# Moving the routing of a mixture of experts behind the attention core's last row scores, and reordering the attention's preparation

**Trace summary.** One profiled execution on the slowest core, in us unless ns is written; L12 is line 12 of the kernel. 1 busy time (PEld: TensorE's weight loads), 2 busy tenths in 40 slices (PEclk: granted clock), 3 DMA queues, 4 the chain that ended last, 5 costly groups with the idle time before them and its releaser, 6 DMA issues. The chain is left out here.

```text
span 2828.6 us, 37778 instructions
## 1 busy us (share of the span) xinstructions
PE 2285.4 (81%) x12282; PEld 1088.8 (38%) x12282; DVE 2241.5 (79%) x4736; ACT 1587.5 (56%) x2440; POOL 1450.9 (51%) x1156
## 2 busy tenths in 40 slices
PE   3699999736994598898888988776699999844995
PEld 2133333434883233333333333233133333333884
DVE  5699999354876399999999999946599999354875
ACT  4177777503663565656646656424277777602663
POOL 5133332173443189889988998854112222263443
PEclk9599999857997699999999999997599999956998
DMA  2333432015763155555555555520200000014774
GB/s 70 102 117 111 142 128 86 18 51 188 236 226 135 44 181 179 175 186 173 176 184 178 183 181 174 179 82 19 79 20 28 24 26 20 2 42 168 234 231 171
DMA packets 126644, 349.91 MB, mean 124 GB/s; under 512 B 33072, under 2 KB 42480, under 8 KB 119536
## 3 DMA queue, kind: packets, MB, share of 16 engines
q1 hardware_dynamic: 115216, 324.14, 34.3%
q0 software_dynamic: 9984, 20.99, 2.0%
q10 hardware_dynamic: 1248, 2.36, 0.3%
HBM read 284.24 MB, written 63.18 MB: 123 GB/s over the span
## 5 line engine op out<-in xcount | busy, mean ns | idle before, releaser
L1809 POOL TENSOR_TENSOR ms_hc<-ms_hs,ms_Cs 128x1024 f32<-128x1024 f32 x256 | 620.1, 2442 | 61.6 <-DVE ms_hs L1775 31.3
L1527 PE MATMUL ms_psY<-ms_hc,identf 128*128 128x512 f32 x1024 | 509.9, 622 | 37.7 <-POOL ms_hc L1809 37.2
L1775 DVE TENSOR_TENSOR_SCAN ms_hs<-ms_dA,ms_psB 128x1024 f32<-128x1024 f32 x208 | 475.5, 2286 | 8.2 <-ACT ms_dA L1691 1.0
L694 ACT ACTIVATE f0c_probs<-f0c_ps 128x512 f32<-128x512 f32 x576 | 309.0, 600 | 128.1 <-PE f0c_ps L609 125.5
L694 ACT ACTIVATE f1c_probs<-f1c_ps 128x512 f32<-128x512 f32 x576 | 309.0, 600 | 113.7 <-PE f1c_ps L609 111.0
L1691 ACT ACTIVATE ms_dA<-ms_delta,ms_negA 128x1024 f32<-128x1024 f32 x208 | 235.0, 1141 | 131.2 <-DVE ms_hs L1775 131.1
L1527 PEld LDWEIGHTS ms_psY<-ms_hc,identf 128*128 128x128 f32 x1024 | 195.0, 197 | 249.3 <-issue 149.2
L1769 DVE TENSOR_TENSOR ms_psB<-ms_psB,ms_du 128x1024 f32<-128x1024 f32 x208 | 252.1, 1212 | 3.5 <-PE ms_psB L1517 2.5
L592 PE MATMUL f1c_ps<-f_KS,f_QS 48*128 48x512 bf16 (+3 forms) x768 | 216.6, 348 | 24.5 <-PEq L1947 19.0
L592 PE MATMUL f0c_ps<-f_KS,f_QS 48*128 48x512 bf16 (+3 forms) x768 | 216.2, 348 | 23.2 <-PEq L1947 18.0
L715 DVE CUSTOM_DVE_ANT_0 f1c_masked<-f1c_ps,f1c_cmask 128x384 f32<-128x384 f32 (+3 forms) x512 | 215.4, 487 | 3.1 <-PE f1c_ps L592 1.4
(11 more groups left out here) (425 smaller groups left out, 4511.7 us busy)
## 6 DMA issues: line engine op xcount, KB each, us to landing
ms_Cs<-c_rows SPq DMA_DIRECT2D x256, 512.0 KB, 4.4
f_experts<-expert_parts SPq DMA_DIRECT2D x46, 1536.0 KB, 7.2
ms_Bs<-c_rows SPq DMA_DIRECT2D x48, 512.0 KB, 3.8
token_rows<-f0c_zero SPq DMA_DIRECT2D x64, 272.0 KB
f_tokens<-token_rows SPq DMA_DIRECT2D x46, 272.0 KB, 2.9
expert_parts<-f0c_parts SPq DMA_DIRECT2D x8, 1536.0 KB, 7.6
f_QS<-q_parts SPq DMA_DIRECT2D x128, 48.0 KB
f_QS<-q_parts SPq DMA_DIRECT2D x192, 32.0 KB
```

What stands on the lines that cost most here:

```text
L694: act.activation(probs[:, hu, f % 3, 0:w], ps2[n % 3][:, 0:w], ACT.Exp, scale=DK ** -0.5).then_inc(s_ex, 1)
L1527: ins = pe.matmul(psY[:, hf], net.identf[:, :], hc[k % HCR][:, hf], start=(n == 0), stop=(n == NS - 1), skip_group_check=True)
L1775: dve.tensor_tensor_scan(hs[k % HSR][:, way], decay[:, way], fed[:, way], 0.0, ALU.mult, ALU.add).then_inc(s_sc, 1)
L1809: pool.tensor_tensor(hc[k % HCR][:, :], hs[k % HSR][:, :], Cs[k % CR][:, :], ALU.mult).then_inc(s_hc, 1)
```

**Old kernel.**

| what | value |
|---|---|
| measured median of three | 2835.15 us (2831.33 to 2835.3) |
| the profiled execution's own time | 2830.4 us |
| span of its trace | 2828.6 us |
| TensorE (matmul) busy | 2285.4 us, 81% |
| VectorE busy | 2241.5 us, 79% |
| ScalarE busy | 1587.5 us, 56% |
| GpSimd busy | 1450.9 us, 51% |

**Reference program.**

```python
def ffn(x):                                # x: (4, 1024, 128)
    h = x + attention(rms_norm(x, norm1_w))
    return h + moe(rms_norm(h, norm2_w))
def attention(x):                          # 16 heads of 8, 4 groups, causal
    xr = rope(x); Q, K, V = xr @ Wq, xr @ Wk, xr @ Wv
    return (softmax(Q @ K.T / sqrt(8) + mask) @ V) @ Wo
def moe(x):                                # 8 experts, the best 2 for each token
    topv, topi = top_k(x @ router_w + router_b, 2)
    comb = sum_k softmax(topv)[k] * one_hot(topi[k])
    return sum_e comb[e] * (((x @ W2 + b2) * silu(x @ W1 + b1)) @ W3 + b3)
x = x + 0.5 * ffn(layernorm(x))
x = x + mamba_block(layernorm(x))
x = x + 0.5 * ffn(layernorm(x))
```

**Modification.** In the core, the steps of the routing are put into slots by a table: batches 0, 1 and 2 start 0, 22 and 44 slots behind the last row score and batch 3 starts 84 behind it, in the two rounds of slots that follow the last unit's. The steps use the row scores' three banks in turn, and ScalarE or VectorE empties each. The sends of batches 0 to 2 are issued from the core's GpSimd program. `attn_out` keeps the sends of batch 3 and the list of tiles. The rows of `token_rows` are cleared in four lumps of 16 stores, and no longer four stores in each unit.

In the preparation the last product of the rotation goes from GpSimd to VectorE, statistics and normed rows are made two batches ahead, each batch has its own scales, and the residual rows of batches 0 and 3 are written by VectorE.

The diff, cut to its core; the steps' bodies that it leaves out are those of the old `attn_out`, on halves of a batch and on the shared banks.

```diff
 def attn_prep(nc, net, pre):
...
-                dve.wait_ge(s_yr, b + 1)
+                ch.link(dve.tensor_tensor(rb[:, :, half:D], y[:, :, 1::2], tab[:, 3, :, :], ALU.mult))
...
+            def residual(b):
+                k = b
+                dve.wait_ge(s_pow, b + 1)
+                for i in range(TB):
+                    ins = dve.tensor_scalar(net.U[:, b * TB + i, :], net.X[:, b * TB + i, :], scale[:, k, 0, i:i + 1],
+                                            bias[:, k, 0, i:i + 1], ALU.mult, ALU.add)
...
             x_stats(0)
             tables()
+            x_stats(1)
             for b in range(NB):
-                if b + 1 < NB:
-                    x_stats(b + 1)
                 rope(b)
-                if b:
+                if b == 0:
+                    residual(b)
+                else:
                     rest(b - 1)
+                if b + 2 < NB:
+                    x_stats(b + 2)
+            residual(NB - 1)
             rest(NB - 1)
...
-            product(0)
             scales(1)
...
-                product(b)
-                if b + 1 < NB:
-                    scales(b + 1)
-                low(b - 1)
-            low(NB - 1)
+            for b in range(NB):
+                if b + 2 < NB:
+                    scales(b + 2)
+                low(b)
...
             normed(0)
+            normed(1)
...
-                if b + 1 < NB:
-                    normed(b + 1)
                 if b:
                     mid(b - 1)
                 high(b)
-                residual(b)
+                if b + 2 < NB:
+                    normed(b + 2)
+                if b in (1, 2):
+                    residual(b)
...
 def attn_core(nc, net, pre, prepare):
...
+        AT = {("A", 0): 0, ("A", 1): 1, ("H", 0): 4, ("H", 1): 5, ("power",): 8, ("normed", 0): 10, ("normed", 1): 11,
+              ("Y", 0): 13, ("Y", 1): 14, ("L",): 17, ("ranks",): 18, ("picks",): 19, ("exp",): 19, ("R",): 21}
+        SINCE = (0, 22, 44, 84)
...
+        def sends(u, f):
+
+            if u == NUNIT - 1 and f >= 4:
+                return [(0, f - 4)]
+            late = {(NUNIT, 0): [(0, i) for i in range(NF - 4, TB)], (NUNIT, 1): [(1, i) for i in range(TB)],
+                    (NUNIT + 1, NF - 1): [(2, i) for i in range(TB)]}
+            return late.get((u, f), [])
...
+            def send(b, i):
+                if i == 0:
+                    pool.wait_ge(s_ix, b + 1)
+                    if prepare and b == 0:
+                        pool.wait_ge(s_zst, 16 * 2 * NPAIR)
+                for k in range(2):
+                    home = bass.IndirectOffsetOnAxis(ap=idx[:, b, k, i:i + 1], axis=0)
+                    pool.indirect_dma_start(out=net.arena[:, :], out_offset=home, in_=y[:, b, i, :],
+                                            in_offset=None).then_inc(net.s_ar[b % 2], 16)
+
             split_maxima(0)
-            for u in range(NUNIT):
+            for u in range(NROUND):
                 for f in range(NF):
+                    for b, i in sends(u, f):
+                        send(b, i)
+                    for q in range(HPG * f, HPG * f + HPG):
+                        for b, step, *_ in steps(u, q):
+                            if step == "power":
+                                power(b)
+                    if u >= NUNIT:
+                        continue
...
-                    for c in range(4):
-                        clear_rows(4 * u + c)
+                    if u < 4:
+                        for c in range(16):
+                            clear_rows(16 * u + c)
...
+            def route(b, step, *half):
...
+                await_turn(pe, n - ROWS)
+                if step == "A":
+                    await_turn(pe, number["unit", GROUPS * (b + 1) - 1, h])
+                    for i in range(4):
+                        ins = pe.transpose(bank[:, i * P:(i + 1) * P], net.AO[:, b * TB + 4 * h + i, :], net.identf[:, :])
...
+            STEP = {"H": project, "normed": normed, "L": logits, "ranks": ranks, "picks": picks, "R": locate}
...
 def attn_out(nc, net, pre):
...
         @block.gpsimd
         def _(pool):
...
+            for i in range(TB):
+                for s in range(2):
+                    home = bass.IndirectOffsetOnAxis(ap=net.idx[:, NB - 1, s, i:i + 1], axis=0)
+                    pool.indirect_dma_start(out=net.arena[:, :], out_offset=home, in_=net.rows[:, NB - 1, i, :],
+                                            in_offset=None).then_inc(net.s_ar[(NB - 1) % 2], 16)
```

More of the change, by code:

```diff
@@ L422, in attn_core @@
         rec = sb("rec", [P, 2, 4, HPG, 1])
+        stats, mv = sb("stats", [P, TB, 6]), sb("mv", [P, TB, 2])
+        var, rstd, msq = sb("var", [P, TB]), sb("rstd", [P, TB]), sb("msq", [P, TB])
+        aoT, y, idx, seen = sb("aoT", [P, S]), net.rows, net.idx, net.seen
+        lg, lm = sb("lg", [P, TB, NE]), sb("lm", [P, TB, NE])
+        top, ssum, rsum = sb("top", [P, TB, 1]), sb("ssum", [P, TB, 1]), sb("rsum", [P, TB, 1])
+        gt, eq = sb("gt", [P, TB, NE, NE]), sb("eq", [P, TB, NE, NE])
+        rank, ex = sb("rank", [P, TB, NE, 1]), sb("ex", [P, TB, NE])
+        pick, slot = sb("pick", [P, TB, NE], BF16), sb("slot", [P, 2, TB, NE])
+        met, prod = sb("met", [P, NE, 1]), sb("prod", [P, 2, TB, NE])
         if prepare:
@@ L440, in fill_at, with steps @@
             return SLOTS * u + q + LEAD
+        AT = {("A", 0): 0, ("A", 1): 1, ("H", 0): 4, ("H", 1): 5, ("power",): 8, ("normed", 0): 10, ("normed", 1): 11,
+              ("Y", 0): 13, ("Y", 1): 14, ("L",): 17, ("ranks",): 18, ("picks",): 19, ("exp",): 19, ("R",): 21}
+        SINCE = (0, 22, 44, 84)
+        BANKED, BY_ACT = ("A", "H", "Y", "L", "R"), ("A", "Y")
+        def steps(u, q):
+            out = []
+            for b in range(NB):
+                d = SLOTS * u + q - (NFILL - LEAD) - SINCE[b]
+                out += [(b,) + step for step, at in AT.items() if at == d]
+            return out
+        def sends(u, f):
[4 more added lines that the diff above has]
+            return late.get((u, f), [])
         def rounds():
@@ L449, in rounds @@
                     number["maxima", 0] = len(number)
-            for u in range(NUNIT + 1):
+            for u in range(NROUND):
                 for q in range(SLOTS):
@@ L453, in rounds @@
                         number["maxima", u + 1] = len(number)
-                    if q in (TURN_O, TURN_P) and u:
+                    if q in (TURN_O, TURN_P) and 1 <= u <= NUNIT:
                         number["unit", u - 1, int(q == TURN_P)] = len(number)
+                    for step in steps(u, q):
+                        if step[1] in BANKED:
+                            number[step] = len(number)
                     if fill_at(u, q) < NFILL:
@@ L460, in attn_core, with turns_copied, turns_read, await_turn @@
         number = rounds()
+        by_act = [len(key) > 1 and key[1] in BY_ACT for key in number]
+        def turns_copied(n):
+            return sum(by_act[0:n + 1])
+        def turns_read(n):
+            return n + 1 - turns_copied(n)
+        def await_turn(eng, n):
+            if by_act[n]:
+                eng.wait_ge(s_p1a, turns_copied(n))
+            else:
+                eng.wait_ge(s_p1r, turns_read(n))
         def turned_maxima(n):
@@ L521, in maxima @@
                 k = u % 2
-                sp.wait_ge(s_p1r, number["maxima", u] + 1)
+                sp.wait_ge(s_p1r, turns_read(number["maxima", u]))
                 if u >= 2:
@@ L652, in turn_unit, with place @@
                     ins = pe.transpose(ps1[n % ROWS][:, i * P:(i + 1) * P], oT[:, c:c + P], net.identf[:, :])
+                ins.then_inc(s_p1f, 1)
+            def place(bank):
+                out = bank[:, 0:TB * NE].rearrange("p (i e) -> p i e", e=NE)
+                pe.matmul(out, net.trib[:, :], pick[:, :, :], start=True, stop=False, skip_group_check=True)
+                for i in range(TB - 1):
+                    n = TB - 1 - i
+                    pe.matmul(out[:, i + 1:TB, :], net.oneb[:, :], pick[:, i:i + 1, :].to_broadcast([P, n, NE]),
+                              start=False, stop=False, skip_group_check=True)
+                return out
@@ new lines, in route @@
+            def route(b, step, *half):
+                if step not in BANKED:
+                    return
+                n = number[(b, step) + half]
+                bank = ps1[n % ROWS]
+                h = half[0] if half else 0
+                await_turn(pe, n - ROWS)
+                if step == "A":
+                    await_turn(pe, number["unit", GROUPS * (b + 1) - 1, h])
+                    for i in range(4):
+                        ins = pe.transpose(bank[:, i * P:(i + 1) * P], net.AO[:, b * TB + 4 * h + i, :], net.identf[:, :])
+                elif step == "H":
+                    await_turn(pe, number[b, "A", h])
+                    for i in range(4):
+                        c = (4 * h + i) * P
```

(140 more changed lines are left out.)

175 lines of the change are left out of this document (28 added, 147 removed).

**Outcome.** The edit hardly moved the run time (-0.22%).

The median of twenty runs is 2828.01 us (2820.9 to 2833.22) against 2832.68 us for the kernel before (2827.45 to 2839.86): a ratio of 0.9978, with a 95% interval of 0.9971 to 0.9985. About 5 us came of the 56 that were forecast. The profiled execution took 2831.7 us, 3.7 above its kernel's median, so small differences between the two traces are not read.

A forecast was written before the change was run, and what follows sets the result against it. Short overlap behind the last row score, with sends a serial GpSimd chain, was taken as the bound. Per layer, 20 us from routing and 9 from preparation, twice 29 is 58, less some 2 for clearing: 2779 us, range 2748 to 2808.

The forecast's parts named there:

- the 12 us: Core's tail: batches' transposes, products and copies on TensorE and ScalarE, over 75% busy, stretch it by about 12 us.
- full serialisation of those queues: Core's tail: routing's dependent steps stall in-order TensorE and ScalarE fully, tail grows 49 us, about 2850 us; slower 0.04.
- a chain of GpSimd sends: Behind the last exponential: ten sends ahead of the last masks, 54 follow, about 70 us; 86 with 16 for waits.
- The 4 us for expert loads: Behind the token request: some 4 us of the saving return because expert loads land beside the tokens.
- The preparation's 9 us a layer: Preparation: batches every 10.5 us instead of 12.8 save 7 us, and 2 come from the end.
- The lumped clearing: First layer's units: clearing rows in four lumps of sixteen may hold up the maxima's round trip, some 2 us.

**Why the prediction was wrong.**

Forecast was 2779 us with a range of 2748 to 2808, and 2828.01 was measured. The direction was right, by 5 us; the size failed, mostly in one term.

**The tail stretches far more than was priced; this is the main cause.** The step that failed is the 12 us by which the prediction let the tail between the last row score and the last exponential grow, for the transposes, products and copies that come on TensorE and ScalarE. It grew by 35: from 30.4 to 65.2 us in the first layer and to 66.3 in the second, about 47 us of the forecast gain for both (70.7 - 24). With the same slots in two further kernels it took 62.6 to 63.8, so 32 to 36 us is the spread.

About half of that, some 16 us, is the work itself: with the steps further apart and no sends in the tail it still takes 46.8 us, at full clock. The prediction read 35.1 busy us of TensorE in a window of 42 us, of which only 31 are the tail; in the tail itself TensorE was busy 27.5 of 30.8 us, so 3 us were free for the 17 that the steps add on it (44.7 against 27.5, both at a clock of 1.00). By the work alone the 12 us were some 4 too few.

The other half, some 17 us, is waits and the clock, for which the 12 us had no term. TensorE's program is in order, so a transpose that waits for normed rows from VectorE and GpSimd, or a place sum that waits for VectorE's picks, stops the key scores behind it, and ScalarE's exponentials with them: 8.7 us of such waits in the first tail, none over 3.1. With them the granted clock went from 1.00 to 0.79 over the tail, that is, part of it at 1.2 GHz and not 2.4. The proof is a pair of kernels, both with batch 0's sends moved behind the last key score, that differ in the distances alone: 2846.3 us with the change's own slots, 2812.3 with 7 more slots ahead of the transposes and 17 ahead of the place sums, and 64 against 47 us in each tail. The clock and standing still were not tried apart, but the pair's traces divide the 17 us: the waits are 6 to 7 us longer, and TensorE is busy 10 us longer (55.1 and 54.7 us against 44.7) with nearly the same instructions, 421 against 411, at a clock of 0.79 and 0.81 and not 1.00. So some 10 us are estimated to be the clock's.

The Trainium skill, page "TensorE: Matmul & The Clock Gate", section "HAM oscillation — how this bites in real kernels", tells of a similar pattern, where short groups of matmuls with longer waits for DMA between them start each time at the low clock. This case's trace agrees that the clock is low behind a wait, 0.75 and 0.61 in the two windows of 13 us that follow the first and the second; here waits of 2.4 and 3.1 us went ahead of it.

The Trainium skill, page "PSUM — Partial Sum Buffer", section "Engine vs sequencer instructions", says that matmuls start and complete in program order. The trace agrees, with key scores that stand behind a waiting transpose for 2.4 us.

The prediction named full serialisation of those queues, 49 us, as the way to a slower kernel. That was the right mechanism in part, without the clock; some 17 us came of waits and clock together, and it was given 4 chances in 100 instead of a share of the likely case.

**The part behind the last exponential came out well, a little better than forecast.** It was priced as a chain of GpSimd sends, 54 of 64 behind the last masks, with 86 us to the token request. Ten sends do stand ahead of the last masks in the trace, and from the last exponential's start at 577.3 to the request at 661.4 it is 84.1. GpSimd waited once for batch 3's variance (2.0 us) and once for the phase's barrier (5.5 us). The 4 us for expert loads that land beside the tokens did not come: the first tile was turned 5.6 us behind its request, 5.7 before. The whole saving there is 37.3 and 38.7 us. That the kernel ended faster at all rests on this: for both layers it is 13 us more than forecast, where the whole came out at 5, so the right direction owes something to luck.

**The preparation's 9 us a layer did not reach the end of the phase.** The engines did finish earlier: the last low part of the keys began at 79.7 us instead of 88.1. But ScalarE's batches only went from 12.8 to 12.0 us (34.6 to 70.7 over three), not to 10.5, and the core's first matmul came at 100.08 instead of 100.76, since the phase ends with 32 loads and a store that the sync engine's queue issues one after the other, from the first pair's key store, which moved by 1.6 us only. With the old preparation put back alone the kernel took 2824.68 us, a ratio to the kernel before of 0.9987 against 0.9978; that is some 2.5 us for the new one in all, not clear of noise, and not 18. The step that failed is the sum by the spacing of ScalarE's batches, which are not what ends the phase. That the queue is what ends it is read from the trace; no run changed the loads.

**The lumped clearing cost 7.5 us, not 2.** First to last maxima went from 380.2 to 387.7 us in the first layer, and back to 380.7 with five stores in each unit, in a kernel of 2815.66 us. In the change's trace TensorE waits twice, 4.8 us in all, for the maxima's parts to land; with the stores spread no such wait is listed. The Trainium skill, page "DMA: Bandwidth & Descriptors", section "Queues, rings and completion order", has descriptors of one issuing engine's queue taken in ring order on each DMA engine. The trace fits: maxima and clearing stores are issued on one queue here, and the loads of the fourth unit's maxima come 3.7 us behind their store, 1.5 before the change.

Put together for both layers, by the two traces, the forecast of −56 loses 47 in the tail, 16 in the preparation and 6 in the clearing, and gains 13 behind the last exponential (76.0 saved, 63 forecast): about 0 is left. The traces' parts give −0.8 (4.7 lost in the first layer, 5.5 gained in the second), the medians −4.7.

**What to carry to other kernels.**

Work that is moved under a busy stretch is to be priced on the busiest in-order engine of that stretch: its own time first, and then each place where that engine's program meets a result that another engine has not finished. A step that needs a round trip through two other engines belongs as many slots later as the round trip takes; here that alone was worth 34 us where no sends stood among the masks, more than the whole change. Before a faster preparation is counted, look for what ends the phase: here, by the trace, it was a queue of loads, not an engine.

**What was not expected of the hardware.**

Waits of 2.4 and 3.1 us, in a tail where TensorE was otherwise nearly always busy, were followed by granted clocks of 0.75 and 0.61, and one of 1.9 us, with the steps somewhat further apart, by 0.62; with 2.3 us of waits in all, none over 0.6, the clock stayed at 1.00. The cost of a short wait in the middle of dense matmuls was larger than the wait: 6 to 7 us more of waits went with 17 us more of time. A GpSimd send, 0.96 us busy and 1.26 from one to the next, holds up whatever GpSimd has to do behind it: four of them ahead of a mask, behind a wait for the places, made TensorE wait 5.4 us.
